# A spectral vision tower on one core: spectra in DRAM laid out image, row, channel instead of row, image, channel

## The edit

The two spectra in DRAM are ordered column, image, row, channel. In the mixing stages, whose code stays as it is, one image of a column is then one run of 48 x 32 floats, 6 KB. A quad's four images no longer lie side by side, so each load and store of an image pass is issued once for each image with its 32 channels (runs of 128 B): 4 loads of Y instead of 1, and 8 stores of X instead of 2 (in every image pass but the final one, which stores none). The counts in the semaphore waits follow. Tiles on the chip and all arithmetic stay. The same edits in the middle pass, and those of the load in the final pass, are cut here.

```diff
--- before.py
+++ after.py
@@ -261,10 +261,10 @@
             if s == 0 and which == 0:
                 take(8, 0, a2[:, 8:12, :].rearrange("p k n -> p (k n)"), fp[0][:, :])
             if s == 0 and which == 1:
-                stored(eng, x_stored, q, 2, 2)
+                stored(eng, x_stored, q, 2, 2 * QI)
                 take(9, 0, xq[:, q.parity, 0, :], fp[1][:, 0:384])
             if s == 1 and which == 0:
-                stored(eng, x_stored, q, 2, 2)
+                stored(eng, x_stored, q, 2, 2 * QI)
                 take(10, 0, xq[:, q.parity, 1, :], fp[0][:, 0:384])
 
         with nc.Block() as blk:
@@ -286,7 +286,8 @@
                 def load_y(q):
                     if not first and q.exists:
                         wait(sp, z_made, (q.n - 2) * ZU + 3)
-                        sp.dma_start(yq[:, q.parity, :, :], T["Y"][q.n]).then_inc(y_loaded[q.parity], 16)
+                        for i in range(QI):
+                            sp.dma_start(yq[:, q.parity, :, C * i:C * i + C], T["Y"][q.n][i]).then_inc(y_loaded[q.parity], 16)
 
                 def body(q):
                     if first:
@@ -424,8 +425,9 @@
                         act.wait_ge(f_act, q.n * FA + FA)
                         act.wait_ge(f_dve, q.n * FD + FD)
                         for e in range(2):
-                            act.dma_start(T["X"][q.n][:, 6 * e:6 * e + 6, :],
-                                          xq[64 * e:64 * e + ROWS, q.parity, :, :].rearrange("p s (k n) -> p (s k) n", k=3)).then_inc(x_stored[q.parity], 16)
+                            for i in range(QI):
+                                act.dma_start(T["X"][q.n][i][:, 6 * e:6 * e + 6, :],
+                                              xq[64 * e:64 * e + ROWS, q.parity, :, :].rearrange("p s (k n) -> p (s k) n", k=3)[:, :, C * i:C * i + C]).then_inc(x_stored[q.parity], 16)
 
                 def store_h(q):
                     if q.exists:
@@ -449,7 +451,7 @@
                 quad_times(act, body)
                 for p in range(2):
                     act.wait_ge(h_stored[p], 16 * QUADS // 2)
-                    act.wait_ge(x_stored[p], 32 * QUADS // 2)
+                    act.wait_ge(x_stored[p], 32 * QI * QUADS // 2)
 
             @blk.tensor
             def _(pe):
@@ -476,7 +478,7 @@
                                               xb[:, 8 * b:8 * b + 8, :, :].rearrange("p j i ch -> p (j i ch)"), ident[:, :])
                     elif k < 3:
                         if k == 0:
-                            loaded(pe, y_loaded, q)
+                            loaded(pe, y_loaded, q, QI)
                         for d in range(4):
                             mm = pe.matmul(turnp[:, 128 * d:128 * d + 128], yq[:, q.parity, 4 * k + d, :], gi[:, :], start=True, stop=True)
                     else:
...
@@ -1318,9 +1323,9 @@
                 quad_times(pe, body)
 
 
-def loaded(eng, sems, q):
-
-    eng.wait_ge(sems[q.parity], q.uses(0) * 16)
+def loaded(eng, sems, q, each=1):
+
+    eng.wait_ge(sems[q.parity], q.uses(0) * 16 * each)
 
 
 def stored(eng, sems, q, before, each=1):
@@ -2422,9 +2427,9 @@
     T = dict(args)
     dram = lambda name, shape: nc.dram_tensor(name, shape, F32, kind="Internal").ap()
     T["h"] = [dram("h_even", [QUADS, 128, PX]), dram("h_odd", [QUADS, 128, PX])]
-    for name, t in (("X", dram("spectrum_in", [M2, ROWS, IMAGES, C])), ("Y", dram("spectrum_out", [M2, ROWS, IMAGES, C]))):
-        T[name] = t.rearrange("k r (q i) c -> q r k (i c)", i=QI)
-        T[name + "k"] = t.rearrange("k r n c -> k n r c")
+    for name, t in (("X", dram("spectrum_in", [M2, IMAGES, ROWS, C])), ("Y", dram("spectrum_out", [M2, IMAGES, ROWS, C]))):
+        T[name] = t.rearrange("k (q i) r c -> q i r k c", i=QI)
+        T[name + "k"] = t
     T["x"] = T["x"].rearrange("(q i) (j r) w c -> q (i j) (r w c)", i=QI, r=2)
     T["tok_rows"] = dram("tok", [IMAGES, H, W])
     T["tok"] = T["tok_rows"].rearrange("(q i) h w -> q i (h w)", i=QI)
```

## The program it belongs to

```python
def spectral_conv(x, w1, w2):                       # M1 = M2 = 12
    x_ft = jnp.fft.rfft2(x)
    out_ft = jnp.zeros((b, w1.shape[1], h, w // 2 + 1), dtype=x_ft.dtype)
    out_ft = out_ft.at[:, :, :M1, :M2].set(jnp.einsum('bixy,ioxy->boxy', x_ft[:, :, :M1, :M2], w1))
    out_ft = out_ft.at[:, :, -M1:, :M2].set(jnp.einsum('bixy,ioxy->boxy', x_ft[:, :, -M1:, :M2], w2))
    return jnp.fft.irfft2(out_ft, s=(h, w))
...
h = layer_norm(x @ fc0_w + fc0_b, ln0_g, ln0_b)     # 128 images of 64x64 pixels, 32 channels
for i in range(4):
    h = spectral_conv(h, w1[i], w2[i]) + conv1x1(h, conv_w[i]) + conv_b[i]
    h = layer_norm(h, ln_g[i], ln_b[i])
    if i < 3: h = gelu(h)
h = (gelu(gelu(h @ fc1_w + fc1_b) @ fc2_w + fc2_b) @ fc3_w + fc3_b)[..., 0]
h = h + attention(layernorm(h))
return h + product_key_ffn(layernorm(h))            # 8 heads, 4096 keys each
```

## The kernel as it stood

| what | value |
|---|---|
| median of three runs | 12885.89 us |
| profiled execution, its own time | 12909.49 us |
| its span | 12907.7 us |
| TensorE (matmul) busy | 11854.1 us, 92% |
| VectorE busy | 9426.7 us, 73% |
| ScalarE busy | 8490.8 us, 66% |
| GpSimd busy | 4916.4 us, 38% |
| DMA packets; of them under 512 B | 876591; 624900 |
| stores of X (`spectrum_in` from `p_xq`) | 256 of 144 KB, 2.4 us from issue to landing |
| loads of X in the mixing stages | 48 of 768 KB, 11.3 us |
| stores of Y in the mixing stages | 48 of 768 KB, 9.5 us |
| loads of Y (`p_yq`) | 128 of 288 KB, 12.6 us |

### Its profile

The page is one execution under the profiler, slowest core; times in us unless marked ns, Lnnn a source line. Parts: engine busy times, 40 slices in busy tenths (PEclk is TensorE's granted clock), DMA queues, the critical chain, the costliest instruction groups (busy, mean ns, idle before and its releaser), DMA issues. The chain is left out here.

```text
span 12907.7 us, 208428 instructions
## 1 busy us (share of the span) xinstructions
PE 11854.1 (92%) x63008; PEld 7450.5 (58%) x63008; DVE 9426.7 (73%) x22601; ACT 8490.8 (66%) x17701; POOL 4916.4 (38%) x4689
## 2 busy tenths in 40 slices
PE   8978996998799789999699779999999999999999
PEld 4546665665566544444388655555555555555555
DVE  6755774776577545555688748888888888888887
ACT  5645663665366346666499647777777777777776
POOL 8966883887488444444200001111111111111110
PEclk9988997999799889999899889999999999999999
DMA  2245446444644621111000130000000000000000
GB/s 91 99 118 149 155 164 134 162 154 154 143 158 156 150 61 47 47 47 53 8 1 1 50 113 7 14 8 14 8 14 7 14 7 14 8 7 14 7 8 12
DMA packets 876591, 831.18 MB, mean 64 GB/s; under 512 B 624900, under 2 KB 821572, under 8 KB 838084
## 3 DMA queue, kind: packets, MB, share of 16 engines
q1 hardware_dynamic: 479236, 472.44, 12.3%
q10 hardware_dynamic: 396288, 346.06, 8.8%
HBM read 448.99 MB, written 369.43 MB: 63 GB/s over the span
## 5 line engine op out<-in xcount | busy, mean ns | idle before, releaser
L2360 PE MATMUL ff_kvp<-ff_w,ff_table 128*128 128x512 f32 x8192 | 4220.0, 597 | 0.2 <-ACT ff_kvt L2247 0.2
L2281 ACT ACTIVATE ff_e<-ff_sump,ff_minus 128x512 f32<-128x512 f32 x4096 | 2813.1, 687 | 1270.0 <-PE ff_sump L2352 1256.1
L2197 DVE SCALAR_TENSOR_TENSOR ff_w<-ff_sump,ff_e 128x512 f32<-128x512 f32 x4096 | 2790.1, 685 | 653.9 <-ACT ff_e L2281 611.1
L2352 PE MATMUL ff_sump<-ff_zt,ff_pick 128*128 128x512 f32 x4096 | 3214.6, 785 | 2.4 <-DVE ff_w L2197 1.5
L730 POOL TENSOR_TENSOR p_rstd<-p_ssq,p_powers 128x16 f32<-128x16 f32 x768 | 2326.8, 3030 | 60.1
L2360 PEld LDWEIGHTS ff_kvp<-ff_w,ff_table 128*128 128x128 f32 x8192 | 1436.1, 190 | 716.4 <-issue 594.7
L2352 PEld LDWEIGHTS ff_sump<-ff_zt,ff_pick 128*128 128x128 f32 x4096 | 776.6, 190 | 1064.5 <-issue 745.7
L2115 POOL TENSOR_TENSOR ff_nthr<-ff_minus,ff_thr 128x1 f32<-128x1 f32 x512 | 96.9, 189 | 2425.1 <-DVE ff_thr L2188 2425.1
L902 PEld LDWEIGHTS p_acc<-p_wconv,p_hin 128*128 128x128 f32 x6144 | 758.0, 194 | 430.2 <-issue 427.7
L2122 POOL TENSOR_TENSOR ff_cand<-ff_best 128x64 f32<-128x64 f32 (+1 forms) x1024 | 253.1, 268 | 1732.1 <-DVE ff_best L2157 1732.1
L902 PE MATMUL p_acc<-p_wconv,p_hin 128*128 128x128 f32 x6144 | 885.0, 288 | 0.0
(11 more groups left out here) (269 smaller groups left out, 23448.0 us busy)
## 6 DMA issues: line engine op xcount, KB each, us to landing
h_odd<-p_hout ACTq DMA_DIRECT2D x64, 2048.0 KB, 6.7
p_hin<-h_odd SPq DMA_DIRECT2D x64, 2048.0 KB, 12.8
h_even<-p_hout ACTq DMA_DIRECT2D x64, 2048.0 KB, 8.0
p_hin<-h_even SPq DMA_DIRECT2D x64, 2048.0 KB, 10.3
spectrum_in<-p_xq ACTq DMA_DIRECT2D x256, 144.0 KB, 2.4
m_xi<-spectrum_in SPq DMA_DIRECT2D x48, 768.0 KB, 11.3
spectrum_out<-m_yo ACTq DMA_DIRECT2D x48, 768.0 KB, 9.5
p_yq<-spectrum_out SPq DMA_DIRECT2D x128, 288.0 KB, 12.6
```

Of the source, the lines that this page charges most:

```text
L2197: dve.scalar_tensor_tensor(out=w[:, c % 4, :], in0=sump[c % 3][:, :], scalar=0.0, in1=e[:, c % 4, :], op0=ALU.is_ge, op1=ALU.mult).then_in ...
L2281: act.activation(e[:, c % 4, :], sump[c % 3][:, :], ACT.Exp, bias=minus8[:, 0:1]).then_inc(exped, 1)
L2352: pe.matmul(sump[c % 3][:, :], pick[:, place % 2, c % 8, :], zt[:, b.parity, place, :], start=True, stop=True).then_inc(summed, 1)
L2360: pe.matmul(kvp[:, :], table[:, b.u, c, :], w[:, c % 4, :], start=(c == 0), stop=(c == KCH - 1)).then_inc(kv_made, 1)
```

## On the chip

The edit cost 2.7% of the run time.

The changed kernel takes 13242.65 us (median; 13234.33 to 13254.65) against 12890.96 us of the kernel before in the same rounds: ratio 1.0273, 95% interval 1.0256 to 1.0291, about 352 us slower. Its profiled span is 13252.9 us, 345.2 us more than before.

What follows compares the result with a forecast made beforehand. It took TensorE and what feeds it to pace the image passes, DMA waits (engines 96% busy) the mixing stages. 12886 - 47 (mixing, net) + 128 (image passes) = 12967, rounded down to 12960 us; range 12840 to 13100, slower 0.65.

Steps and rivals of the forecast that it cites:

- The main cause: Image passes: eight stores on ScalarE's queue stand before the activation that frees the transpose bank, 2.5 us more, so TensorE waits.
- The term that failed: Image passes: TensorE waits some 1.5 us, gets little back; counted as 1.0 us for each of 128 quads, 128 us.
- The length of the burst: Image passes, ScalarE's queue: eight stores of X take about 3.3 us, against 0.83 us for two, 2.5 us more.
- The discount: Image passes: of TensorE's wait of some 1.5 us at the transpose bank, 1.0 us is counted for each quad.
- The mixing stages: Mixing: 6 KB runs end DMA waits; steps 6.0 us instead of 7.0, 45 us less over 11 x 4 steps.
- the landing of the last stores: End of the mixing stages: the last stores' landing takes about 10 us less.
- two reasons: Mixing: steps stay above 5.1 us, since that pace asks about 300 GB/s and a low clock lengthens the groups.
- The starts of the passes: Starts of the passes: first spectra come in 128 B pieces, so 8 us of the gain are lost again.
- The strongest way to the other side: Slack absorbs all but 0.2 us a quad (26 us), mixing steps fall to 5.1 us: 12830 us; faster given 0.22.

## Afterwards

### Why the prediction had the direction right and the size wrong

**The main cause, which it named.** The kernel became slower (12890.96 to 13242.65 us) because ScalarE issues eight stores of X in one burst for each quad of images instead of two, and its next activation, which frees the bank for TensorE's next transposes, waits behind them. With the same eight stores issued from SyncE instead, the changed kernel took 12792.44 us against 12887.18 of the kernel before: all of the loss is gone. With the stores of the kernel before cut into eight, and nothing else changed, it took 13292.13 us: 404.5 of the 442 us that the change costs in the passes that store X are there without the new layout. The prediction had foreseen this mechanism, and a middle pass where the DMA engines, 43% busy, have room for the 128 B pieces. Both hold: with the stores on SyncE the share was 0.49 and a middle pass no longer than before (1012 us against 1016).

**The term that failed: 1.0 us lost for each of 128 quads, 128 us in sum.** Measured, the first pass and the three middle passes lost 442 us (154.9 + 287.2), 3.45 us a quad: 2.15 us of TensorE idle and 1.30 us of TensorE working at a lower clock (275.0 and 167.0 us in sum). The term was mis-sized in four places.

- *The length of the burst.* Eight issues were taken as four times the 0.83 us of two, 3.3 us. They took 3.9 us in a middle pass: an issue with none right ahead of it takes 0.32 us and each one behind it about 0.5 us, so that four times the time of two is too little for eight. ScalarE's gap grew by 3.0 us (1.07 to 4.09) and not by 2.5. The cost hangs on the issue and hardly on what it moves: eight stores of 48 or 96 pieces each took 3.68 us.
- *The discount.* TensorE came to the bank 1.06 us after it was free (2525.94 against 2524.88 us in the trace before); from this slack the prediction had worked out a stall of 1.5 us for TensorE and then counted 1.0, with no row for the difference. The first middle pass shows none: its TensorE busy time rose by 35.7 us (932.05 to 967.72) within 101.4 us, so 65.7 us are idle time, 2.05 us for each of 32 quads. That is the gap's 3.0 us less the slack of 1.0. The slack was right: with four stores, which widen the gap by 0.91 us, the three middle passes grew by only 13.3 us in 96 quads.
- *The clock.* The prediction had priced the stall and not what follows it. TensorE's same instructions took 35.7 us longer in the first middle pass, 1.1 us a quad, at a mean granted clock of 0.94 instead of 0.97, and 70.3 us longer in the first pass (764.78 to 835.11 us), 2.2 us a quad, at 0.90 instead of 0.99. Behind one stall of 4.61 us in the first pass sixteen matmuls took 1.96 us, where the same sixteen took 1.09 us later, the two levels of 1.2 and 2.4 GHz. With the stores on SyncE the clock is 0.97 to 0.99 again.
- *The first pass.* It was priced by a row of a middle pass. It has no slack of 1 us: with four stores instead of two, 1.0 us more of gap a quad, TensorE's wait behind it grew by 0.9 us (32.8 to 63.7 us in 33 places), and the pass by 65.3 us in 32 quads, 2.04 us each, of which 1.5 us are clock. With the change's eight stores it grew by 4.84 us each.

The burst is what hurts, not the number of issues. With the same eight stores issued two at a time in four slots, the kernel took 12847.8 us against 12891.06, although each issue was as long as in the burst. Part of that is slack, as each gap is short, and part is that an issue can run beside an activation; the run does not part the two.

**The mixing stages: gain right, size too small.** Their steps were put at 6.0 us instead of 7.0, 45 us in four stages, and the landing of the last stores at 10 us less. The 44 steps came to 5.33 us each instead of 7.17 (315.6 to 234.6 us), and the four stages became 93.0 us shorter (616.7 to 523.8 us). The last stores' landing gave 2.8 us a stage, as foreseen. The prediction had stayed above the shortest step of before (5.1 us) for two reasons, and neither held back the steps. The first was that about 300 GB/s would be asked: the DMA engines moved 297 GB/s in the middle of the first stage at a share of 0.89, and of the DMA waits only short ones of 1.3 us and less are left in its steps. The second was that a low clock would lengthen TensorE's groups: the clock was low together with the DMA waits, and without them it is 0.94 over the steps of the first stage instead of 0.68 (TensorE busy 72.65 and 52.62 us with the same instructions). What had set the step before was the rate of the DMA engines with 128 B pieces: 1.57 MB a step at 218 GB/s are 7.2 us (an estimate from the trace before). That the waits kept the clock down is read from the two traces, as no run took the waits away by other means; and how much a better clock alone would have given is not shown.

The two errors worked against each other: 442 us lost where 128 were counted, and 93 us gained where 47 were counted. The first is much the larger.

**The starts of the passes: foreseen as 8 us more, measured as none.** The final pass, with its loads of Y in 128 B pieces and no stores of X, took 1723.7 us (1723.6 before), and in the first middle pass TensorE begins with the loaded spectra 11.9 us after the stage's first issue (1147.19 to 1159.06), where it had been 12.5 us (1016.55 to 1029.09).

By the Trainium skill, "DMA: Bandwidth & Descriptors", section "Issuing engines are not separate DMA queues", issuing from several engines saves only the time of the sequencer that initiates them, usually small beside the DMA itself. This case's runs agree on the first half, since the landing times stay (1.8 us for a store of X of 36 KB from either queue). They do not show the time as small: 0.48 us an issue stands beside 1.8 us to the landing, and moving eight of them a quad was worth 450 us (13242.65 to 12792.44).

The strongest way to the other side, at 12830 us, was a stall absorbed but for 0.2 us a quad and mixing steps of 5.1 us. Its first half failed (3.45 us a quad), its second nearly came true (5.33 us), and with the stores on another queue or spread the kernel lands near there (12792.44 and 12847.8 us).

### What to carry to other kernels

Before a DMA is cut into more parts, look at which queue issues them: on an engine that computes, a burst of issues holds back its next instruction, and costs TensorE what exceeds the slack of the next hand-over. Then add what the stall takes from the clock: here 97 us beside 190 us of idle time in the three middle passes, 70 beside 85 in the first, and 48 beside 17 there with four stores. Measure the slack in each pass by itself. Issue such stores from a queue that has nothing else to do (12792 us here), or spread them one or two at a time between activations (12848 us).

In a stage with short TensorE groups, ask first whether the DMA engines set the step: their rate stood at 218 GB/s here, and the bytes of a step divided by it gave the step. TensorE's low clock went with the waits here. Once longer runs have taken these away, price the step by a step of the old trace that waited for no DMA (5.1 us here; 5.33 us were measured).

### What the runs showed of the hardware that was not expected

- A DMA issue on ScalarE's queue took 0.32 us with none right ahead of it and about 0.5 us behind another (median 0.479 us over 768 of them in the middle passes), nearly whatever its pieces: 3.89 us for eight of 288 pieces, 3.68 us for eight of 48 or 96.
- An issue can run while the activation ahead of it executes: two issues of 0.84 us in sum, begun 0.01 us after the start of an activation of 0.60 us, left a gap of only 0.30 us.
- In the mixing stage before, with runs of 128 B, the DMA engines moved 217 to 218 GB/s at the most, at a share that the profile counts at 1.43 (mean 210 GB/s from 940 to 990 us; loads and stores together). In runs of 6 KB the same steps ran at 297 GB/s with a share of 0.89.
- One more microsecond of ScalarE's gap a quad in the first pass, with a pass mean of 0.93 for the clock instead of 0.99, cost TensorE 48 us of busy time (764.78 to 813.02) and 17 us of idle time.
